# First pieces of the output projection in the base weights' region, base loaded last, four early sums, low halves on GpSimd

## What was changed

Wo has 13 slots: four in the region that held the base weights, loaded behind the fourth group's weights, and nine in the group regions. The base weights are loaded last, each 512 KB piece into a Wo slot once that slot's piece is used. GpSimd makes the low halves of Wo's pieces 0 to 6, in four parts a piece, paced by the steps; DVE makes those of pieces 7 to 15 and of all base pieces. The sums move to banks 2, 0 (tile 0) and 1, 5 (tile 1); twenty units stand in the draining rounds; the final stage's last matmuls are interleaved in another order. The diff, cut:

```diff
+WO_EARLY = 4
-WO_SLOTS = 12
+WO_SLOTS = WO_EARLY + 3 * WO_PER
+WO_POOL = 7
+WO_PARTS = 4
+POOL_PER_STEP = 2
+WO_SECOND, WO_RATE = 12, 3
+BASE_AFTER = [WO_EARLY + c // 2 for c in range(KC)]
-WO_TAIL = {(0, "kvB"): [(0, 0), (0, 1)], (0, "t"): [(1, 0)], (0, "pt"): [(1, 1)], (0, "s"): [(2, 0), (2, 1)],
-           (1, "pt"): [(3, 0), (3, 1)]}
-WO_ORDER = []
-for x in range(WO_AHEAD, WO_N + WO_LAG):
-    WO_ORDER += [(1, x - WO_LAG)] + ([(0, x)] if x < WO_N else [])
+WO_TAIL = {(-1, "kvA"): [],
+           (0, "kvB"): [(0, 0, 0), (0, 0, 1), (0, 1, 0), (0, 1, 1)], (0, "v"): [(0, 2, 0), (0, 2, 1), (0, 3, 0), (0, 3, 1)],
+           (0, "t"): [(0, 4, 0), (0, 4, 1)], (0, "pt"): [(1, 0, 0), (1, 0, 1)],
+           (0, "s"): [(1, 1, 0), (1, 1, 1), (1, 2, 0), (1, 2, 1)], (1, "v"): [(1, 3, 0), (1, 3, 1)], (1, "pt"): [(1, 4, 0), (1, 4, 1)]}
+WO_SPLIT = WO_N - 4
+WO_ORDER = [(t, x, y) for x in range(WO_SPLIT) for t in range(TILES) for y in range(2) if (t, x, y) not in WO_TAIL_SET]
+WO_ORDER += [(t, x, y) for t in range(TILES) for x in range(WO_SPLIT, WO_N) for y in range(2)]
...
 def weights_stage(nc, io, m):
+    homes = [thirds[WO_THIRDS[c // per]][:, (c % per) * HID:(c % per + 1) * HID] for c in range(KC)]
...
-            eng.wait_ge(m.x_split, 2 * TILES)
+        elif piece[0] == "base":
+            eng.wait_ge(m.wo_used, BASE_AFTER[piece[1]] + 1)
...
 def wo_weights_stage(nc, io, m):
-    late = D.take(WO_PER, N)
+    early = [m.base[:, i * N:(i + 1) * N] for i in range(WO_EARLY)]
+    slots = early + [m.Wg_words[third][:, i * N:(i + 1) * N] for third in WO_THIRDS for i in range(WO_PER)]
...
     def load(eng, x):
-        if x >= WO_SLOTS:
+        if x < WO_EARLY:
+            eng.wait_ge(m.x_split, 2 * TILES)
+        elif x < WO_SLOTS:
+            eng.wait_ge(m.q_done, (KVH - 2 + (x - WO_EARLY) // WO_PER) * TILES)
+        else:
             eng.wait_ge(m.wo_used, x - WO_SLOTS + 1)
-        elif x < 3 * WO_PER:
-            eng.wait_ge(m.q_done, (KVH - 2 + x // WO_PER) * TILES)
-        else:
-            eng.wait_ge(m.o_copied, STEPS)
...
+    def low(eng, engine, x, done, parts):
...
+        n = N // parts
+        for i in range(parts):
+            if parts > 1:
+                part = x * WO_PARTS + i
+                turn = 1 + part // POOL_PER_STEP if x < WO_EARLY else WO_SECOND + (part - WO_EARLY * WO_PARTS) // WO_RATE
+                eng.wait_ge(m.kt_copied, min(turn + 1, STEPS))
+            part = words[:, i * n:(i + 1) * n]
+            high, rest = halves(part)
+            last = engine.tensor_tensor(rest, part, high, ALU.subtract)
+        last.then_inc(done, 1)
...
 def output_stage(nc, io, m, wo):
-    Y = [[bank[0], bank[1]], [bank[3], bank[4]]]
-    XT = [bank[i][:].rearrange("p (c n) -> p c n", c=4) for i in (5, 6)]
-    F = [[bank[7], bank[2]], [bank[3], bank[4]]]
-    LG, LWT = bank[0], bank[1]
+    Y = [[bank[2], bank[0]], [bank[1], bank[5]]]
+    XT = [bank[i][:].rearrange("p (c n) -> p c n", c=4) for i in (6, 3)]
+    F = [[bank[7], bank[4]], [bank[1], bank[5]]]
+    LG, LWT = bank[0], bank[2]
...
+    def project(pe, t, x, y):
+        if x == 0:
+            if (t, y) == (0, 0):
+                pe.wait_ge(m.kv_copied, KVH)
+            elif (t, y) == (1, 1):
+                pe.wait_ge(m.kt_copied, STEPS)
+                pe.wait_ge(m.kt_high, STEPS)
+                pe.wait_ge(m.eG_done, KVH)
+            else:
+                pe.wait_ge(m.q_read, STEPS - 1 + t)
+                pe.wait_ge(m.qexp_done, STEPS - 1 + t)
...
 def add_bias(pool, t):
+        pool.wait_ge(lw_ready, t + 1)
...
-        wo_lows = {(STEPS - 2, "pta"): [0], (STEPS - 1, "ss"): [1], (STEPS - 1, "pta"): [2], (STEPS, "ss"): [3], (STEPS, "pta"): [4, 5],
-                   (STEPS + 1, "pta"): [6, 7]}
+        wo_lows = {(STEPS, "pta"): [WO_POOL], (STEPS + 1, "pta"): [WO_POOL + 1]}
...
+            wts["load"](sp, "ag")
+            wts["load"](sp, "lb")
+            for piece in LOADS[3 * PAIRS:4 * PAIRS]:
+                wts["load"](sp, piece)
+            for x in range(WO_EARLY):
+                wo["load"](sp, x)
+            for piece in LOADS[4 * PAIRS:]:
+                wts["load"](sp, piece)
+            for x in range(WO_EARLY, WO_N):
+                wo["load"](sp, x)
+            for c in range(KC):
+                wts["load"](sp, ("base", c))
...
+            for x in range(WO_POOL):
+                wo["low_pool"](pool, x)
...
             out["x_transpose"](pe, 1)
+            out["base"](pe, 0, 1, range(KC // 4))
             out["lw_transpose"](pe, 0)
-            out["base"](pe, 0, 1)
-            out["lora"](pe, 0)
+            out["base"](pe, 0, 1, range(KC // 4, KC))
             out["gates"](pe, 1)
+            for y in range(2):
+                out["lora"](pe, 0, y)
             out["base"](pe, 1, 0)
             out["lw_transpose"](pe, 1)
-            out["base"](pe, 1, 1)
-            out["lora"](pe, 1)
+            out["base"](pe, 1, 1, range(KC // 2))
+            out["lora"](pe, 1, 0)
+            out["base"](pe, 1, 1, range(KC // 2, KC))
+            out["lora"](pe, 1, 1)
...
-            for x in range(WO_LOOP, WO_N):
-                wo["low"](dve, x)
+            for x in range(WO_POOL + 2, WO_N):
+                wo["low_dve"](dve, x)
+            for c in range(KC):
+                wts["low_base"](dve, c)
```

More of the change, by code:

```diff
@@ L53 @@
 PAIRS = KC // 2
[L54 to L60, removed]
+LOADS = [("w", g, i) for g in range(KVH) for i in range(PAIRS)]
 AUX_PARTS = 4
@@ L64 @@
 SLOT = 2 * GW
-AUX_SEMS = 4
 WO_N = HEADS // 2
-WO_LAG = 4
 WO_PER = 3
+WO_EARLY = 4
 WO_THIRDS = [2, 0, 1]
-WO_SLOTS = 12
-WO_LOOP = 8
-V_LAG = 2
-WO_AHEAD = 4
-WO_TAIL = {(0, "kvB"): [(0, 0), (0, 1)], (0, "t"): [(1, 0)], (0, "pt"): [(1, 1)], (0, "s"): [(2, 0), (2, 1)],
-           (1, "pt"): [(3, 0), (3, 1)]}
-WO_ORDER = []
-for x in range(WO_AHEAD, WO_N + WO_LAG):
-    WO_ORDER += [(1, x - WO_LAG)] + ([(0, x)] if x < WO_N else [])
+WO_SLOTS = WO_EARLY + 3 * WO_PER
[4 more added lines that the diff above has]
+BASE_AFTER = [WO_EARLY + c // 2 for c in range(KC)]
+V_LAG = 2
+WO_TAIL = {(-1, "kvA"): [],
[3 rows of a table added]
+WO_TAIL_SET = {u for units in WO_TAIL.values() for u in units}
+WO_SPLIT = WO_N - 4
+WO_ORDER = [(t, x, y) for x in range(WO_SPLIT) for t in range(TILES) for y in range(2) if (t, x, y) not in WO_TAIL_SET]
+WO_ORDER += [(t, x, y) for t in range(TILES) for x in range(WO_SPLIT, WO_N) for y in range(2)]
 def constants():
@@ L503, in weights_stage @@
     sem = m.sem
-    w_in, aux_in = [sem(f"w_in{i}") for i in range(RING)], [sem(f"aux_in{i}") for i in range(AUX_SEMS)]
-    w_first, w_second, w_ready, aux_ready = sem("w_first"), sem("w_second"), sem("w_ready"), sem("aux_ready")
+    w_in, base_in = [sem(f"w_in{i}") for i in range(RING)], [sem(f"base_in{i}") for i in range(KC)]
+    ag_in, lb_in = sem("ag_in"), sem("lb_in")
+    w_first, w_second, w_ready, aux_ready, base_ready = (sem(n) for n in ("w_first", "w_second", "w_ready", "aux_ready", "base_ready"))
+    thirds = m.Wg_words
+    per = KC * GW // HID
+    homes = [thirds[WO_THIRDS[c // per]][:, (c % per) * HID:(c % per + 1) * HID] for c in range(KC)]
+    m.BT = [[halves(words)[i] for words in homes] for i in range(2)]
     def home(piece):
@@ L512, in home @@
             return words, io["wqkv"][g, :, 2 * i * GW:(2 * i + 2) * GW], w_in[(g * PAIRS + i) % RING], g // 3 + 1
-        turn = AUX.index(piece)
         if piece[0] == "base":
-            words, src = m.base[:, piece[1] * HID:(piece[1] + 1) * HID], io["base"][piece[1]]
-        elif piece == "ag":
-            words, src = m.AG_words[:], io["ag"]
-        else:
-            words, src = m.LB_words[:], io["lb"]
-        return words, src, aux_in[turn % AUX_SEMS], turn // AUX_SEMS + 1
+            return homes[piece[1]], io["base"][piece[1]], base_in[piece[1]], 1
+        if piece == "ag":
+            return m.AG_words[:], io["ag"], ag_in, 1
+        return m.LB_words[:], io["lb"], lb_in, 1
     def split(eng, g, i):
@@ L528, in split, with aux_split, base_split @@
             positive(eng, w_second, i + 1 - FIRST_POOL)
-    def aux_split(eng, piece):
-        eng.wait_ge(aux_ready, AUX.index(piece) + 1)
+    def aux_split(eng):
+        eng.wait_ge(aux_ready, 2)
+    def base_split(eng):
+        eng.wait_ge(base_ready, KC)
     def load(eng, piece):
@@ L536, in load @@
             positive(eng, m.q_done, (piece[1] - 2) * TILES)
-        else:
-            eng.wait_ge(m.x_split, 2 * TILES)
-            turn = AUX.index(piece)
-            if turn >= AUX_SEMS:
-                aux_split(eng, AUX[turn - AUX_SEMS])
+        elif piece[0] == "base":
+            eng.wait_ge(m.wo_used, BASE_AFTER[piece[1]] + 1)
         eng.dma_start(words, src).then_inc(landed, 16)
@@ L564, in low_later, with low_base @@
         low(dve, nc.vector, ("w", g, i), w_ready)
-    m.weights_split, m.aux_split = split, aux_split
```

(104 more changed lines are left out.)

## The program it belongs to

```python
h = tok_ref(A_abslog, A_phase, x, 1024)            # (32, 64, 1024)
n = layernorm(h)
q, k, v = n @ Wq, n @ Wk, n @ Wv                   # 32 query heads, 8 key/value heads of 128
g = log_sigmoid(k) / 16
o_lin = gla_scan(softmax(q), softmax(k), v, g)
y = sliding_window_attn(rope(q), rope(k), v)       # blocks of 64
h = h + bf16(0.5 * y + 0.5 * o_lin) @ Wo           # Wo: 4096 x 1024
x = layernorm(h)
w, sel = top_k(x @ gate_w.T, 2); w = softmax(w)    # 8 experts of rank 16
h = h + x @ base_w.T + base_b + 2 * sum_e w_e * (x @ A_e.T) @ B_e.T
```

## Where the time went without the edit

| | |
|---|---|
| time, median of 3 | 362.01 us (361.29 to 363.06) |
| the profiled execution's own time | 361.66 us |
| span of its slowest core (4) | 359.9 us (all cores 356.3 to 359.9) |
| mean granted TensorE clock, by core | 0.948 to 0.971 of full speed |
| PE busy | 301.8 us (84% of the span) |
| DVE busy | 272.7 us (76%) |
| ACT busy | 155.8 us (43%) |
| GpSimd busy | 63.6 us (18%) |

### Its profile

The page is one execution under the profiler, slowest core; times in us unless marked ns, Lnnn a source line. Parts: engine busy times, 40 slices in busy tenths (PEclk is TensorE's granted clock), DMA queues, the critical chain, the costliest instruction groups (busy, mean ns, idle before and its releaser), DMA issues.

```text
span 359.9 us, 5730 instructions; the slowest of 8 cores (356.3 to 359.9 us)
## 1 busy us (share of the span) xinstructions
PE 301.8 (84%) x2016; PEld 171.8 (48%) x2041; DVE 272.7 (76%) x455; ACT 155.8 (43%) x556; POOL 63.6 (18%) x63
## 2 busy tenths in 40 slices
PE   1307469999899999999999999992859999999896
PEld 0107456465375564655756647541423444445452
DVE  3899956979989979899799898799378577047441
ACT  2926171546565676475656765665222000002100
POOL 0258911650802506100000000000000000014000
PEclk9999957999999999999999999999587999999999
DMA  6992005999095193560831905509102993000011
GB/s 141 312 330 92 2 1 141 274 291 327 25 244 228 44 291 133 118 235 0 221 132 61 290 3 159 193 0 300 52 0 69 286 333 132 0 1 2 0 58 60
DMA packets 10621, 50.20 MB, mean 139 GB/s; under 512 B 1696, under 2 KB 2432, under 8 KB 8544
## 3 DMA queue, kind: packets, MB, share of 16 engines
q1 hardware_dynamic: 10336, 49.42, 43.3%
q10 hardware_dynamic: 256, 0.40, 0.7%
HBM read 48.77 MB, written 1.05 MB: 138 GB/s over the span
## 4 chain that ended last, share of the span: by engine, by line
PE 53%; DVE 29%; issue 8%; ACT 6%; DMA 2%; another core or an unknown queue 2%; DVEq 0%; SPq 0%; ACTq 0%
PE bank L1014 15%; PE bank L679 7%; PE bank L680 7%; PE bank L678 6%; DVE group L551 6%; DVE group L601 3%; PE bank L775 2%; DMA ident_bf<-in_ident_bf 2%; PE bank L716 2%; PE bank L714 2%; PE bank L758 2%; DVE base_parts L328 1%; ACT work L808 1%; DVE work L900 1%
## 5 line engine op out<-in xcount | busy, mean ns | idle before, releaser
L679 PE MATMUL bank<-group,x_high 128*128 128x256 f16 (+1 forms) x256 | 85.7, 335 | 2.3 <-issue 2.2
L680 PE MATMUL bank<-group,x_low 128*128 128x256 bf16 (+1 forms) x256 | 85.5, 334 | 0.0
L678 PE MATMUL bank<-group,x_high 128*128 128x256 bf16 (+1 forms) x241 | 79.9, 332 | 0.7 <-DVE x_low L485 0.7
L551 DVE TENSOR_TENSOR group<-group 128x1536 f16<-128x1536 f32 x30 | 63.2, 2111 | 0.0
L1014 PE MATMUL bank<-group,oT 128*128 128x512 bf16 (+1 forms) x203 | 52.1, 406 | 6.4 <-DVE work L884 5.2
L551 POOL TENSOR_TENSOR base_parts<-base_parts 128x256 f16<-128x256 f32 x32 | 28.9, 938 | 49.8 <-DMA base_parts<-in_base 49.8
L1109 POOL TENSOR_TENSOR h_rows<-h_rows,bias 128x1024 f32<-128x1024 f32 x2 | 4.8, 2390 | 182.6 <-DVE work L1104 182.6
L1014 PEld LDWEIGHTS bank<-group,oT 128*128 128x128 bf16 x208 | 20.4, 99 | 34.7 <-DVE work L884 5.7
L678 PEld LDWEIGHTS bank<-group,x_high 128*128 128x128 f16 x256 | 24.9, 97 | 23.3 <-issue 8.1
L680 PEld LDWEIGHTS bank<-group,x_low 128*128 128x128 f16 x256 | 24.8, 97 | 19.3
L601 DVE TENSOR_TENSOR group<-group 128x2048 f16<-128x2048 f32 x13 | 33.2, 2604 | 0.4 <-DMA group<-in_wo 0.4
(11 more groups left out here) (186 smaller groups left out, 531.5 us busy)
## 6 DMA issues: line engine op xcount, KB each, us to landing
group<-in_wqkv SPq DMA_DIRECT2D x32, 768.0 KB, 12.1
group<-in_wo SPq DMA_DIRECT2D x13, 1024.0 KB, 12.1
base_parts<-in_base SPq DMA_DIRECT2D x8, 512.0 KB, 15.2
work<-in_wo SPq DMA_DIRECT2D x3, 1024.0 KB, 9.9
out_rows<-h_rows SPq DMA_DIRECT2D x4, 256.0 KB, 2.2
ag<-in_ag SPq DMA_DIRECT2D x1, 544.0 KB, 5.9
bias<-in_base_b SPq DMA_DIRECT2D x1, 512.0 KB, 12.2
lb<-in_lb SPq DMA_DIRECT2D x1, 512.0 KB, 13.3
```

The source lines that it names most:

```text
L551: last = engine.tensor_tensor(rest, part, high, ALU.subtract)
L678: mm(out, xh[:, c, tok], wv[0], start=(c == 0), stop=False, skip_group_check=True)
L679: mm(out, xh[:, c, tok], wv[1], start=False, stop=False, skip_group_check=True)
L680: last = mm(out, xl[:, c, tok], wv[0], start=False, stop=(c == KC - 1), skip_group_check=True)
```

## Expected

TensorE was taken to bound the kernel until about 240 us, but not in the draining rounds. 13 us from filling the drain plus 0.5 us from the finish gave 362.0 - 13.5 = 348.5 us, range 344.5 to 354.5.

## Measured

The edit saved 6.2% of the run time.

The changed kernel takes 339.86 us (median of 4, 339.35 to 341.34) against 362.53 us of the kernel before beside it: ratio 0.938, interval 0.933 to 0.943. The profiled execution took 341.34 us, the span of its slowest core is 339.8 us (all cores 336.7 to 339.8).

What follows compares the result with a forecast made beforehand.

Steps and rivals of the forecast that it cites:

- the slack: Attention drain, 240 to 275 us: TensorE idle 13.1 us, plus about 5.5 us from lowered clock, 18.6 us together.
- Filling is never complete ... so I count 13 us: Drain: the last steps' scores, softmax and values remain a chain, so 13 us of 18.6 us are gained.
- the change leaves TensorE's work before 240 us alone: Until about 240 us TensorE bounds the kernel and its work there is unchanged; no gain was counted.
- The finish: Final stage: the interleaved order of its last matmuls gives 0.5 us more.
- The feared slip: Base weights, loaded last with VectorE's halves behind, arrive some 16 us after the residual should start: 364.5 us; slower, chance 0.03.
- The bank: Drain: the longest TensorE wait, 5.2 us, is the first output unit's for the bank of the last query projection.

## Review

### Why the prediction was wrong

The main cause of the 22.7 us is that the drain of the attention pipeline, where TensorE was idle or at a lowered clock for 18.6 of 35 us, now keeps it busy at the full clock, and two parts of the change each do most of that alone. A unit is four matmuls of the output projection. With only eight units in the drain and eight low halves of Wo on VectorE, where the kernel before had both, and all else as changed, the kernel took 353.1 us. Giving the halves to GpSimd brought that to 343.2 us, placing twenty units instead of eight brought it to 342.4 us, and both together 339.9 us: 9.9 and 10.6 us alone, 13.2 us together. The halves lay in front of what TensorE waited for; the extra units are work that can be run while it waits. Either way the long idle piece goes, and with it the clock loss behind it.

The other 8.2 us lie between the kernel before (361.3 us beside these runs) and that kernel of 353.1 us. By the medians over the cores, 3.3 us lie ahead of the drain, 2.5 in it, 0.8 in the output projection behind it and 1.0 in the final stage, 7.6 in sum. No run takes these apart fully; what is known of them stands below.

In the list, steps are the 16 steps of attention, counted from 0; the drain is the time from the query transposes of step 13 to the last output copy of attention.

- **The place and the size of the slack were right.** The prediction counted 13.1 us idle and 5.5 us of lost clock between 240 and 275 us. All but 2.0 us of it was there to be had.
- **"Filling is never complete ... so I count 13 us" failed.** On the median core the drain and the output projection behind it went from 91.8 to 74.7 us, 17.1 us. Between 240 and 275 us TensorE is now busy 33.0 us at a granted clock of 1.0. The term took the last steps' chain through VectorE and ScalarE as a floor that keeps 5.6 us of the slack open, with no row for that size. It was not such a floor, for two reasons. The chain itself was shorter once VectorE's halves were off it: with only eight units placed, the drain then took 30.1 us of its 42.7, at the full clock. The twelve added units need 11.0 us, and 7.3 us of that lengthens the drain, in place of 10.8 us behind it; the work was longer than the chain, so TensorE became the bound. And even with eight halves left on VectorE, twenty units brought the drain and the projection to 77.4 us, 14.4 us less than before: more than the 13 us forecast for both parts together.
- **That the change leaves TensorE's work before 240 us alone was true of the work and missed the time.** From the first projection to step 13 it takes 173.2 us for 175.8, 2.6 us less that the sum had no term for. Before, GpSimd made the base weights' halves there unpaced, and TensorE waited 2.9 us on the slowest core (1.9 to 3.8 over the cores) for VectorE's query decays, products of two SBUF tiles; now it waits 0.8 us (0.8 to 1.0). The runs fit this cause: between steps 1 and 5 the kernel before took 48.5 us, the changed one 47.3, one whose early halves of Wo were all on VectorE (GpSimd with next to nothing to do there) 46.7, and one whose GpSimd made its first pieces unpaced 52.1. The order of the loads changed as well and was not tried alone, so its share of the 2.6 us stays open.
- **The finish was 1.0 us, not 0.5.** The final stage takes 35.3 us for 36.3. Before, TensorE waited 1.0 us in it for the expert weights; that wait is gone. The 0.5 us had no row behind it, and the reordering was not undone alone.
- **The feared slip did not come.** The prediction's way to slower was that the base weights, loaded last, would be ready too late. VectorE had made all their halves by 295 us, and then waited 4.8 us for the sums of tile 0: TensorE was the later one.
- **The bank.** The prediction put the longest wait, 5.2 us, down to the bank of the last query projection. It read this as the wait of the first output unit; it was the second's, as the first unit's bank came free earlier. The bank was where TensorE stood, but most of the length came from the halves. With eight units, the halves on VectorE and the bank free, a wait of 5.1 us stood at the next consumer of the same query work, the transposes. With the old banks, eight units and the halves on GpSimd the bank wait was 1.4 us, and the old banks cost 0.9 us of the drain. The bank pays most with twenty units in the drain: with the old bank put back there alone the drain grew by 3.9 us, 2.5 of them by the clock, and the time by some 5 us.

The sum on the median core: 2.6 + 17.1 + 1.0 = 20.7 us, against 20.5 us of span and 21.5 to 22.7 us of time, depending on which runs of the kernel before are taken (361.3 or 362.5 us). Set into the prediction's own sum, the 17.1 us for its 13 give 362.0 - 17.1 - 0.5 = 344.4 us, about the lower end of its range; the missing 2.6 us and the finish take it out.

### What to carry to other kernels

Where an engine is idle behind a chain of another engine, there are two cures, a shorter chain and independent work in the gap, and here they were substitutes: undoing one from the full change cost 2.5 and 3.3 us, undoing both 13.2 us. So price them from the state without either. Before a chain is taken as a floor, take out the movable work in it and set the independent work beside what is left: the longer of the two bounds the stretch. And count the clock in: a gap long enough to lower it costs again behind its end.

### What the runs showed of the hardware

- GpSimd beside VectorE: with GpSimd busy without a break, a VectorE product of two SBUF tiles (128x512 f32) took 1524 ns for 688, a subtraction in SBUF that makes a low half (128x1536) 2254 ns for 1993, and a subtraction that reads PSUM 692 ns for 686. The Trainium skill, "GPSIMD Engine Reference", section "1. Specifications", says that GpSimd's SBUF interfaces are shared with VectorE and that this contends with VectorE instructions that have two SBUF inputs. By that rule, the trace agrees on both sides: two inputs in SBUF slow down, one in PSUM does not.
- The clock: with eight units in the drain and the halves on VectorE, idle pieces of 5.1 and 3.4 us stood in or ahead of stretches with granted clocks of 0.73 and 0.69, and the matmuls right behind each ran at 0.50, the lower of the two levels (1.2 and 2.4 GHz); a mean between 0.5 and 1 over a stretch is a mix of them. It fell as well where no single piece was long: with the first sum in the last query bank, 1.5 us idle, 1.2 us of work and 2.4 us idle were followed by sixteen matmuls in 6.24 us for 3.73. With pieces of 1.5, 1.6 and 1.6 us over 16 us, as with eight units and the halves on GpSimd, it stayed at 1.0.
